# Deformable rounds with their PE queue, offset bases and late values in another order; the nearest-match sums in another order, with an end of fewer operations; two norms by halves

### What does this kernel compute?

```python
def _L1_conv_ref(x, W):                      # 32 filters, 9 taps, 32 channels
    ...
        return jnp.sum(jnp.abs(wc[None, :, :, None] - P[:, None, :, :]), axis=2)
    ...
    neg_l2 = -jnp.sqrt(jnp.maximum(d2, EPS))
    out = neg_l2 + jax.lax.stop_gradient(neg_l1 - neg_l2)

    def _dcnv4(t, H, W, Wv, bv, Wom, bom, Wo):
        value = (t @ Wv + bv).reshape(N, H, W, G, Cg)
        om = (t @ Wom + bom).reshape(N, H, W, G, 3 * K)      # G = 4, K = 9
        ...
        sampled = _bilinear_gather(value, loc_y, loc_x)
        out = (sampled * mask[..., None]).sum(axis=4)
        return out.reshape(N, L, C) @ Wo
    ...
    t = _dcnv4(t, ...)                       # first round
    y = jax.nn.relu(_bn(y, gamma, beta))
    t = _dcnv4(t, ...)                       # second round
    y = _bn(y, gamma, beta)
    y = y + shortcut
    return jnp.einsum('nchw,oc->nohw', y, Wc)
...
x = x + _L1_conv_ref(_ln_c(x), L1_conv_W)
t = t + _L1_ffn_ref(_ln_t(t), ...)           # the layer norm in it is norm(3)
x = x + _L2_conv_ref(_ln_c(x), ...)
t = t + _L2_ffn_ref(_ln_t(t), ...)           # the layer norm in it is norm(5)
```

### What does the change do?

In the nearest match one tap goes from DVE to ACT, PE's order of jobs comes from a small model of the three engines (times in units of 10 ns) in place of a list sorted by ends, and the linear sums and norms sit at other jobs. The residual is put into banks 7 and 6 ahead of the sums, in place of fill matmuls. The square root is subtracted twice by PE (the "minus" identity) and DVE's end is one operation for each half instead of two. Norms 3 and 5 centre the first half before the second is summed. In the deformable rounds five bases of the second round are put down during the first round's batch norm in place of fills, of which bank 7's had stood in the round itself; two fill matmuls ahead of product 1 are gone; the spread waits for one part of the values only; DVE's last modulation stands one sample later; ACT makes the second image's row hat before the second hat of the first image; and the spreads, turns and late values stand behind other products.

```diff
@@ -34,8 +34,8 @@
 LAST_PIECES = ((0, 0), (0, 1), (1, 0), (1, 1), (0, 2), (1, 2))
-PAIR_ROWS_AFTER = {(0, 1): (0, 2), (0, 2): (2, 5), (1, 0): (5, 7), (1, 1): (7, 9)}
-ROWS_AFTER = {(1, 2): (0, 2), (2, 0): (2, 3), (2, 1): (3, 4), (2, 2): (4, 5), (3, 0): (5, 6), (3, 1): (6, 7), (3, 2): (7, 9)}
+PAIR_ROWS_AFTER = {(0, 1): (0, 2), (1, 0): (2, 4), (1, 1): (4, 7), (1, 2): (7, 9)}
+ROWS_AFTER = {(2, 0): (0, 1), (2, 1): (1, 3), (2, 2): (3, 5), (3, 0): (5, 6), (3, 1): (6, 8), (3, 2): (8, 9)}
 HXN = K9 * NPIX
@@ -46,6 +46,7 @@
 FAR = 2.0 ** 100
+STAGGERED = (3, 5)
 APART = (2, 6,)
@@ -62,11 +63,12 @@
 SLOT = B * NPIX
-ON_ACT1 = (4, 4, 4, 4, 4, 4, 3, 3)
+ON_ACT1 = (4, 4, 4, 4, 4, 4, 4, 3)
 IN_PAIRS = (2, 1, 1, 1, 1, 1, 1, 1)
-ONE, TWO, ABS, SQUARE_TIME, D2_TIME = 12, 37, 20, 23, 11
-FILL_SPREAD, FILL_APART = 6, (1, 3)
-LINEAR_AT, SQUARE_AT, NORM_AT, D2_AT = 8, 11, 36, 27
+RING = 3
+FIRST, ONE, TWO, ABS, SUM, LINEAR, SQUARE, NORM, D2S = (75, 120), 120, 359, 191, 86, 520, 230, 260, 110
+FILL_APART = (1, 3)
+LINEAR_AT, SQUARE_AT, NORM_AT, D2_AT = 12, 11, 30, 27
@@ -81,15 +83,38 @@
     dve = [(two if 0 < k < n - 1 and k * m // (n - 2) > (k - 1) * m // (n - 2) else one).pop(0) for k in range(n)]
-    ends = []
-    for jobs, on_dve in ((dve, True), (act, False)):
-        t = 0
-        for k, (g, taps) in enumerate(jobs):
-            t += (TWO if len(taps) == 2 else ONE) if on_dve else ABS
-            ends.append((t, on_dve, k, g))
-            if k == (D2_AT if on_dve else SQUARE_AT):
-                t += D2_TIME if on_dve else SQUARE_TIME
-    return dve, act, [job[1:] for job in sorted(ends)]
+    return dve, act, in_order_of_readiness(dve, act)
+def in_order_of_readiness(dve, act):
+    jobs = {True: dve, False: act}
+    made = {True: [FIRST[0]], False: [FIRST[1]]}
+    used = {True: [], False: []}
+    pe, linear, norm = FIRST[0], 0, 0
+    order = []
+    while len(order) < len(dve) + len(act):
+        for on_dve in (True, False):
+            k = len(used[on_dve])
+            while len(made[on_dve]) <= min(k, len(jobs[on_dve]) - 1):
+                j = len(made[on_dve])
+                t = max([made[on_dve][-1]] + used[on_dve][j - RING:j - RING + 1] * (j >= RING))
+                if on_dve and j == D2_AT + 1:
+                    t = max(t, norm) + D2S
+                if not on_dve and j == SQUARE_AT + 1:
+                    t = max(t, linear) + SQUARE
+                made[on_dve].append(t + (ABS if not on_dve else TWO if len(dve[j][1]) == 2 else ONE))
+        ready = [(made[w][len(used[w])], w) for w in (True, False) if len(used[w]) < len(jobs[w])]
+        t, w = min(ready)
+        k = len(used[w])
+        pe = max(pe, t) + SUM
+        used[w].append(pe)
+        if len(order) == LINEAR_AT:
+            pe = linear = pe + LINEAR
+        if len(order) == NORM_AT:
+            pe = norm = pe + NORM
+        order.append((w, k, jobs[w][k][0]))
+    return order
...
@@ -222,7 +247,7 @@
         twice = lambda b: ((b, 0), (b, NPIX))
-        moe_out, halves_out = ((bank[7], 0), (bank[6], 0)), ((bank[4], 0), (bank[6], 0))
+        moe_out, halves_out = ((bank[7], 0), (bank[6], 0)), ((bank[7], 0), (bank[6], 0))
         NORM_SRC = (twice(bank[4]), None, moe_out, halves_out, twice(bank[7]), halves_out, moe_out, twice(bank[2]))
...
@@ -621,7 +647,8 @@
             act.wait_ge(d2_ready, 1)
-            act.activation(D2[:, :], D2[:, :], ACT.Sqrt).then_inc(l2_ready, 1)
+            act.activation(view(SQ, 0, [[WW, HH], [NPIX, NBH], [1, WW]]), view(D2, 0, [[2 * WW, HH], [WW, NBH], [1, WW]]),
+                           ACT.Sqrt).then_inc(l2_ready, 1)
             norm(3, "eps5", then=ACT.Exp)
@@ -693,6 +720,8 @@
                             right_edge(turn, 2 + t)
+                        if b == 0 and t == 0:
+                            rows_hat(i + 1)
                         if t == 0 and b > 1:
@@ -701,8 +730,6 @@
                             rows_apart(turn, B4, B4, ROWS_AFTER[b, t])
-                    if b == 0:
-                        rows_hat(i + 1)
                 for bh in range(NBH):
@@ -813,16 +840,27 @@
                     return
-                for bh in range(NBH):
+                def summed(bh):
...
                         dve.wait_ge(sums, first + step * bh)
-                    ins = dve.tensor_reduce(one(s16, bh), x(bh), AX.X, ALU.add)
                     links[0] += 1
-                    ins.then_inc(dve_chain, 1)
-                for bh in range(NBH):
-                    dve.wait_ge(dve_chain, links[0] - 1 + bh)
+                    dve.tensor_reduce(one(s16, bh), x(bh), AX.X, ALU.add).then_inc(dve_chain, 1)
+                def centre(bh, sums_made):
+                    dve.wait_ge(dve_chain, sums_made)
                     dve.scalar_tensor_tensor(of(XN, bh), per_tile(s16, bh), -1.0 / C, x(bh), ALU.mult,
...
+                summed(0)
+                if n in STAGGERED:
+                    centre(0, links[0])
+                    summed(1)
+                else:
+                    summed(1)
+                    centre(0, links[0] - 1)
+                centre(1, links[0])
                 for bh in range(NBH):
@@ -1010,9 +1048,8 @@
                 acc, l1, l2 = (view(t, bh * at, [[step, HH], [1, WW]]) for t, at, step in
-                               ((ACC, NPIX, WW), (bank[2], WW, 2 * WW), (D2, WW, 2 * WW)))
-                link(dve.scalar_tensor_tensor(acc, l1, wsd[:, 0:1], l2, ALU.subtract, ALU.subtract))
-                dve.scalar_tensor_tensor(acc, acc, -1.0, l2, ALU.mult, ALU.subtract).then_inc(lo_ready, 1)
+                               ((ACC, NPIX, WW), (bank[2], WW, 2 * WW), (SQ, NPIX, WW)))
+                dve.scalar_tensor_tensor(acc, l1, wsd[:, 0:1], l2, ALU.subtract, ALU.subtract).then_inc(lo_ready, 1)
             norm(3, lo_turned, 1)
@@ -1072,7 +1109,7 @@
                                             view(BV, 0, [[1, VALS], [0, count]]), ALU.add)
-                ins.then_inc(val_used, 1)
+                    ins.then_inc(last_row_used if first else val_used, 1)
@@ -1134,13 +1171,13 @@
                         sample(i, *divmod(u, 2))
-                        if b == 0 and u == 0:
+                        if b == 0 and u == 1:
                             modulation(turn, 3)
...
                             sums(i, *LAST_PIECES[0])
-                        if b in (2, 3) and u == 2:
+                        if b in (2, 3) and u == 4:
                             value_piece(turn, b - 2)
@@ -1521,7 +1558,9 @@
-            keep_warm(bank[5], FILL_SPREAD)
+            pe.wait_ge(xt_kept, 2)
+            for bh in range(NBH):
+                residual(halves_out[bh][0], 0, bh * NPIX, NPIX)
             two_images = lambda slot, j: view(slot, 2 * j * WW, [[B * WW, HH], [1, 2 * WW]])
@@ -1556,14 +1595,16 @@
                     ins.then_inc(l2_done, 1)
-            pe.wait_ge(xt_kept, 2)
-            for bh in range(NBH):
-                residual(halves_out[bh][0], 0, bh * NPIX, NPIX)
+            minus = cv("minus", 128)
+            pe.wait_ge(l2_ready, 1)
+            for g in range(4):
+                pe.matmul(halves_out[g // 2][0][:, g % 2 * P:(g % 2 + 1) * P], SQ[:, g * P:(g + 1) * P], minus,
+                          start=False, stop=False, skip_group_check=True)
             for bh in range(NBH):
...
                     g = 2 * bh + half
-                    ins = pe.matmul(halves_out[bh][0][:, half * P:(half + 1) * P], ACC[:, g * P:(g + 1) * P], ident,
+                    ins = pe.matmul(halves_out[bh][0][:, half * P:(half + 1) * P], ACC[:, g * P:(g + 1) * P], minus,
                                     start=False, stop=True, skip_group_check=True)
@@ -1571,21 +1612,25 @@
-            def based():
-                pe.wait_ge(base_ready, 1)
-                pe.matmul(bank[4][:, 0:6 * KG], ident, base[:, :], start=True, stop=False, skip_group_check=True)
+            def based(bk, col, half, images):
+                pe.matmul(bk[:, col:col + images * 3 * KG], ident, view(base, half * 3 * KG, [[0, images], [1, 3 * KG]]), start=(col == 0),
+                          stop=False, skip_group_check=True)
+            def based_ahead():
+                based(bank[1], 0, 1, B4 - 1)
+                based(bank[3], 0, 0, B4)
+            def based_first():
                 for half in range(2):
-                    pe.matmul(bank[half][:, 0:9 * KG], ident, view(base, half * 3 * KG, [[0, 3], [1, 3 * KG]]), start=True, stop=False,
-                              skip_group_check=True)
-                based_late(bank[3], 0)
-            def based_late(bk, half):
-                pe.matmul(bk[:, 0:12 * KG], ident, view(base, half * 3 * KG, [[0, 4], [1, 3 * KG]]), start=True, stop=False,
-                          skip_group_check=True)
-            based()
+                    based(bank[4], half * 3 * KG, half, 1)
+                based(bank[0], 0, 0, B4 - 1)
+            pe.wait_ge(base_ready, 1)
+            based_ahead()
+            based_first()
             norm(4)
```

(31 more changed lines are left out.)

### Where does the old version spend its time?

One profiled execution on the slowest core, in us unless ns is written; L12 is line 12 of the kernel. 1 busy time (PEld: TensorE's weight loads), 2 busy tenths in 40 slices (PEclk: granted clock), 3 DMA queues, 4 the chain that ended last, 5 costly groups with the idle time before them and its releaser, 6 DMA issues.

```text
span 408.3 us, 9797 instructions
## 1 busy us (share of the span) xinstructions
PE 375.8 (92%) x3954; PEld 255.1 (62%) x3954; DVE 334.1 (82%) x681; ACT 253.0 (62%) x481; POOL 171.7 (42%) x152
## 2 busy tenths in 40 slices
PE   6889899899899999999999999999999987999897
PEld 5676823223246756766677666767778766666575
DVE  3899797999973497999998588999997697999451
ACT  4864496998936559764430579654412537899471
POOL 5005000000000068899997458999995051301000
PEclk9998999999999999999999999999999999999999
DMA  7300040000015000000000000000000000000000
GB/s 294 153 3 0 2 99 2 0 2 2 2 39 243 0 2 3 2 2 2 2 2 0 2 2 2 2 2 2 2 2 1 2 0 2 2 2 1 2 2 26
DMA packets 1628, 9.28 MB, mean 23 GB/s; under 512 B 208, under 2 KB 976, under 8 KB 1104
## 3 DMA queue, kind: packets, MB, share of 16 engines
q1 hardware_dynamic: 1440, 8.59, 6.0%
q10 hardware_dynamic: 144, 0.07, 0.1%
HBM read 7.40 MB, written 0.26 MB: 19 GB/s over the span
## 4 chain that ended last, share of the span: by engine, by line
DVE 35%; PE 24%; POOL 21%; issue 12%; ACT 7%; DMA 1%; DVEq 0%; SPq 0%; POOLq 0%; ACTq 0%
PE bank L1540 6%; POOL wb L402 6%; POOL PRD L402 6%; POOL HY L381 3%; PE bank L1259 3%; POOL PRD L411 3%; DVE RINGS L902 3%; ACT RINGS L749 3%; DVE RINGS L1209 2%; DVE RINGS L988 2%; DVE wb L1091 2%; DVE RINGS L979 2%; POOL wb L411 2%; PE bank L1529 2%; DVE PRD L1091 2%
## 5 line engine op out<-in xcount | busy, mean ns | idle before, releaser
L1633 PE MATMUL bank<-VB,RINGS 64*128 64x144 f32 x1152 | 94.1, 299 | 5.1 <-DVE PRD L1091 2.3
L1633 PEld LDWEIGHTS bank<-VB,RINGS 64*128 64x128 f32 x1152 | 75.8, 186 | 27.8 <-issue 14.4
L676 ACT ACTIVATE RINGS<-bank,cst 128x768 f32<-128x768 f32 x48 | 43.2, 899 | 45.0 <-PE bank L1614 45.0
L1259 PE MATMUL bank<-cst 128*128 128x128 f32 x370 | 55.0, 289 | 0.0
L1091 DVE TENSOR_TENSOR PRD<-bank,HY 128x864 f32<-128x864 f32 x48 | 50.5, 1051 | 3.7 <-PE bank L1633 3.6
L1091 DVE TENSOR_TENSOR wb<-bank,HY 128x864 f32<-128x864 f32 x48 | 50.4, 1050 | 3.2 <-PE bank L1633 3.0
L1259 PEld LDWEIGHTS bank<-cst 128*128 128x128 f32 x370 | 48.1, 198 | 5.5 <-issue 3.1
L606 ACT ACTIVATE RINGS<-PRD,wb 128x2048 f32<-128x2048 f32 (+1 forms) x21 | 39.5, 1923 | 4.7 <-PE bank L1540 3.3
L1540 PE MATMUL bank<-RINGS,cst 128*32 128x512 f32 x336 | 39.6, 594 | 2.2 <-DVE RINGS L988 2.0
L402 POOL TENSOR_TENSOR PRD<-PRD 128x864 f32<-128x864 f32 x16 | 32.5, 2030 | 10.1 <-DVE PRD L1091 10.1
L1614 PE MATMUL bank<-RINGS,cst 32*128 32x256 f32 x288 | 34.0, 425 | 2.1 <-DVE VB L1073 0.9
(11 more groups left out here) (293 smaller groups left out, 693.8 us busy)
## 6 DMA issues: line engine op xcount, KB each, us to landing
wd<-in_wd SPq DMA_DIRECT2D x1, 2793.0 KB, 10.0
wb<-in_wb SPq DMA_DIRECT2D x1, 2112.0 KB, 10.1
wc<-in_wc SPq DMA_DIRECT2D x1, 1027.0 KB, 12.3
cst<-in_cst SPq DMA_DIRECT2D x1, 767.5 KB, 5.3
PRD<-PRD SPq DMA_DIRECT2D x1, 324.0 KB, 3.5
PRD<-PRD SPq DMA_DIRECT2D x1, 323.9 KB, 5.6
PRD<-PRD SPq DMA_DIRECT2D x1, 323.8 KB, 5.9
XC<-in_x SPq DMA_DIRECT2D x2, 128.0 KB, 2.4
```

The lines of the kernel that those rows point to most:

```text
L676: act.activation(view(HX, hx, [[NPIX, 3], [1, NPIX]]), view(bank[4], 0, [[512, 3], [1, NPIX]]), ACT.Relu, scale=-1.0, bias=cv("mx", 1)).th ...
L1259: pe.matmul(bk[:, 0:P], ident, ident, start=True, stop=True)
L1633: ins = pe.matmul(view(bank[q % 2 * 2 + gp], k3 * NR, [[3 * NR, 2 * CG], [1, NR]]), view(HX, b % 2 * HXN + (3 * t + k3) * NPIX + half * P, ...
```

### What were the times without the change?

| what | before |
|---|---|
| median of 3 runs (lowest to highest) | 410.02 us (409.78 to 410.25) |
| the profiled execution, its time and its span | 410.12 us, 408.3 us |
| busy share of the span: PE, DVE, ACT, POOL | 92%, 82%, 62%, 42% |
| chain that ended last, by engine | DVE 35%, PE 24%, POOL 21%, issue 12%, ACT 7% |
| nearest match, from its first sums to the turned result | about 50 to 121 us of the span |
| first round, its batch norm included | about 142 to 228 us |
| second round, its batch norm included | about 228 to 315 us |

### What was expected?

No single engine was taken to bound the whole, so stages were summed: 1.5 + 1.2 + 0.3 + 2.4 + 1.4 = 6.8 us, or 403.2 us, put at 403.6 us for ramps partly lost again; range 400.5 to 407.5 us.

### Faster or slower?

New time over old: 0.990, so faster.

The changed kernel takes 406.05 us (405.11 to 406.22, 4 runs) against 409.90 us (409.71 to 410.25, 4 runs) for the kernel before on the same chip: a ratio of 0.990, 95% interval 0.988 to 0.992. The profiled executions took 406.04 us (span 404.2 us) and 410.12 us (span 408.3 us).

What follows compares the result with a forecast made beforehand.

Steps and rivals of the forecast that it cites:

- the start of the rounds: Deformable rounds: without the 0.71 us fill and with DVE's modulation later, the third sample and POOL's first addition come sooner.
- Sums of the nearest match: Nearest match: later linear sum, order by readiness and one DVE tap fewer return half of DVE's 3 us: 1.5 us.
- End of the nearest match: Path to norm 3: one DVE operation fewer per half, residual off PE's path, first half centred early: about 1.2 us.
- Early centring in norms 3 and 5: First half centred before the second sum: norm 5 gains about 0.3 us, norm 3 a part of its 1.2 us.
- Second round's first offsets: Start of the second round: first offsets no longer stand behind two wide bases, about 0.9 us.
- The ramps: Starts of both rounds, the only part an order can help: 1.4 us in the first, 1.5 us in the second.
- the row hat made earlier by ACT: Second round, 242 to 251 us, DVE idle for 2.35 us and ACT full: may free about 1 us.
- nothing helps in the middle: Middle of the rounds: DVE (32.50 us) and POOL (31.02 us) fill 33 us, so no order helps there.
- The strongest case for slower: Row hat and later spreads delay products 3 us per round, sums' order stalls PE 2 us: about 413 us; slower 0.07.

Runs made afterwards that it cites:

- three further moves: Bank 7's second-round base moved into fills ahead of the last samples, square root's subtraction split, late values one sample earlier, against the changed kernel: 403.19 us.

### Why the forecast held, and what it got wrong

I forecast 403.6 us: gains of 6.8 us, less 0.4 us lost again. The kernel went from 409.90 to 406.05 us, inside the range of 400.5 to 407.5 us but in its slower part: the forecast terms gave 5.0 us in the two traces, and stages that I had put at nothing lost 0.96 us. The main cause of the gain is the order of work in the two deformable rounds: 1.10 us in the first round and 1.63 us in the second, each from its first offsets on, by the two traces. A further 1.38 us come from the L1 sums of the nearest match, 0.69 us from their end. With PE's order of the rounds put back alone the kernel took 408.01 us and each round 0.95 to 1.02 us more; with ACT's order alone put back each round took 0.55 to 0.57 us more; with the start of the rounds alone put back (two fills, a wait for all values, an early modulation) 0.39 and 0.44 us more. These sum to more than a round's gain, so they are not independent of each other.

What was forecast, point by point:

- **Sums of the nearest match, 1.5 us:** measured 1.38 us, but not for the reason given. I argued that a later place of the linear sums would starve DVE and ACT less. With that place alone put back the stage took 0.25 us more, and in the changed kernel DVE is as idle around these sums as before (busy for 7.07 us of 10 against 7.02); only ACT is less idle (7.85 us against 6.69). With the tap alone back on DVE it took 67.04 us, with the old order but the tap on ACT 67.02 us, with both new 65.60 us and with both old 66.98 us: the tap and the order gain only together. The engine whose last slot comes last sets the end. With the tap on DVE that is DVE in either order (65.21 and 65.79 us after PE's first sum); with the tap on ACT in the old order it is ACT (64.83 us, with 6.22 us of idle time); with both new they end together (63.50 and 63.59 us), ACT being idle for 4.79 us only. One tap more on ACT, tried together with three further moves that are told below, made the stage 1.51 us longer, with ACT last.
- **End of the nearest match, 1.2 us:** measured 0.69 us. The operation taken from DVE became eight matmuls of 1.16 us on PE, behind the last sums, so PE turned DVE's result only at 118.02 us, although DVE's first half was through at about 117.66 us (half of its 0.88 us from 117.22 us). With these matmuls split, one half ahead of each half of DVE's result, the stage was only 0.05 us shorter. A part of the 1.2 us was the early centring, which is next.
- **Early centring in norms 3 and 5, 0.3 us and a part of the 1.2 us:** measured nothing. Without it both stages took as long within 0.01 us. DVE's queue holds the sums, centrings and variances almost back to back, and an earlier first centring puts the first variance behind the second centring. The Trainium skill (Perfetto Trace Analysis, Tensor Engine Instruction) says that DVE's execution queue is strictly first in, first out. The trace of norm 5 agrees: the first variance starts at 314.91 us, behind the second centring at 314.58 us, and moved by 0.1 us only (from 1.68 us after the first sum to 1.58 us).
- **Second round's first offsets, 0.9 us:** measured 0.21 us. The bases left the path behind the variance, as I said, but three of them now stand ahead of the product of the squares and take 2.16 us where fills took 1.50 us. I counted the place they left and not the place they went to. With one of the three moved into the fills ahead of the last samples, the offsets came 0.73 us earlier, in all the 0.9 us that I had forecast.
- **The ramps, 1.4 us in the first round and 1.5 us in the second:** measured 1.10 and 1.63 us. The place and the size hold: in the 9 us behind POOL's first addition DVE worked for 8.03 us instead of 6.85 us in the first round and for 8.01 us instead of 6.73 us in the second. The means hold in part. I named the row hat made earlier by ACT (about 1 us) and the start of the rounds; put back alone they cost 0.55 to 0.57 us and 0.39 to 0.44 us. The largest one, PE's order of spreads, turns and late values (0.95 to 1.02 us), had no term in my sum. I said that nothing helps in the middle, where DVE and POOL are full. That held for all but one place: PE waited 0.8 us in each round for the last late values, and adding them one sample earlier took 0.91 us out of each round.
- **Not forecast:** losses in the profiled execution, 0.35 us at the start (below) and two more. The second expert choice's entry (the second top-2 layer) took 0.35 us more at a lower granted clock (below). The first expert layer took 18.57 us instead of 18.31 us: DVE waited 0.53 us instead of 0.17 us for ACT's sum of exponentials. Over all traces that stage took 18.29 to 18.31 us in the three kernels with the old number of taps on ACT, 18.56 or 18.57 us in the nine with one tap more and 18.40 us in the one with two more, where DVE's wait was 0.17 us again. What links them stays open.

The strongest case for slower, held-up products and stalled sums, did not come: the rounds and the sums all got shorter. Its 413 us did not follow from its own terms either: 3 us in each round and 2 us in the sums on top of the forecast 403.6 us make 411.6 us.

### What carries over to other kernels?

When work moves into a gap, compare its length with the filler that it replaces and look at what waits at the gap's end: three bases in place of fills that were 0.66 us shorter gave back most of the 0.9 us that they had saved. Where several engines hand work to one another through small rings, look at which of them ends last before moving work or order: here each change alone left one engine late (67.0 us), and both together paid 1.4 us. In a stage where two engines are full, search for the one wait of a third: moving one small addition by one place was worth 0.91 us per round, and with one base moved too the kernel went to 403.19 us.

### What did the runs show of the hardware?

The granted clock fell in five of the thirteen traces for about 7 us at the entry of the second top-2 layer, in a sixth for about 3 us, in two more only behind that entry, and not in the others, of nearly the same instructions. In stretches of 2 us of the changed kernel (the third number from the right is the granted clock):

```profile
316.00:318.00 2.00, 1.34 (x7) 0.82 (x8) 0.97 (x4) 1.58 (x6) 0.00 (x0) 1.00 0.00 0
318.00:320.00 2.00, 2.00 (x16) 1.86 (x20) 0.67 (x3) 1.46 (x2) 0.00 (x0) 0.65 0.03 8
320.00:322.00 2.00, 2.00 (x14) 1.19 (x11) 1.79 (x7) 0.78 (x3) 0.00 (x0) 0.50 0.00 0
```

and with ACT's order of the rounds put back:

```profile
316.00:318.00 2.00, 1.09 (x8) 0.49 (x6) 1.46 (x5) 1.38 (x5) 0.00 (x0) 1.00 0.00 0
318.00:320.00 2.00, 2.00 (x23) 1.81 (x26) 0.42 (x2) 1.87 (x3) 0.00 (x0) 1.00 0.03 8
320.00:322.00 2.00, 2.00 (x22) 1.56 (x14) 1.79 (x7) 0.77 (x2) 0.00 (x0) 1.00 0.00 0
```

With only the linear sums' place put back:

```profile
316.00:318.00 2.00, 1.09 (x6) 0.61 (x6) 1.30 (x5) 1.33 (x5) 0.00 (x0) 1.00 0.00 0
318.00:320.00 2.00, 2.00 (x14) 1.81 (x17) 0.28 (x1) 1.77 (x3) 0.00 (x0) 0.70 0.04 8
320.00:322.00 2.00, 2.00 (x17) 1.20 (x14) 1.76 (x8) 0.35 (x1) 0.00 (x0) 0.50 0.00 0
```

The 1.00 and the 0.50 are the two levels, 2.4 and 1.2 GHz; 0.65 and 0.70 are means of stretches in which the clock fell. The Trainium skill (TensorE: Matmul & The Clock Gate, What's actually happening) knows the same two levels. These rows agree. PE had been busy for 1.34 us of the 2 us before the first fall and for 1.09 us before the second; in the trace between them it was busy for the same 1.09 us and the clock stayed. So these rows don't tell the executions that fall from those that don't, and no run here shows why. The stage took 6.96 or 6.97 us wherever the clock stayed up to its end, 6.96 us with the fall of about 3 us too, and 7.31 to 7.57 us in the five traces that fell for long.

The first 51 us also vary between kernels that do the same there: PE's first turn in the first norm came between 8.49 and 9.71 us in the traces, behind a fixed number of fill matmuls that ran through faster or slower (6 or 7 of them in 1 us at first and 10 or 11 later, while the profile gives the granted clock as 1.00 throughout). From that turn to PE's first L1 sum all thirteen traces took 42.46 to 42.50 us. So the 0.35 us of the profiled loss at the start, 0.34 us of them ahead of that turn, belong to no part of the change.
